# Differential attention: where the second exponential of the four small query tiles is taken

### What does this kernel compute?

```python
scores = softmax(energy / sqrt(D))               # two maps per head, causal
diff = scores[:, 0] - lam * scores[:, 1]
diff = softmax(where(causal, NEG, diff))         # the second exponential
att = einsum('bhqv,bvhd->bqhd', diff, v)
```

### What was edited?

For the units with t < 4, `shift` computes only a bias of one number per row, minus the maximum times the inverted sum. ACT then takes the exponential of the difference in place, with that bias and the inverted sum as scale, before PE transposes it. The copy of the transposed chunk out of PSUM is then a plain copy. The four large tiles stay as they were.

```diff
--- before.py
+++ after.py
@@ -78,6 +78,17 @@
 
 Q_AFTER = (1, 2)
 UB = 4
+EXP_FIRST = 4
+
+
+def early_weights(h, u):
+
+    return 4 * h + sum(t < EXP_FIRST for t in TILES[:u])
+
+
+def shifted(h, u):
+
+    return 4 * h + sum(t >= EXP_FIRST for t in TILES[:u])
 
 
 def score_banks(k):
@@ -253,6 +264,7 @@
             zsum = sba("zsum", [P, UB, 2])
             zrec = sba("zrec", [P, UB, 2])
             zlam = sba("zlam", [P, UB])
+            wbias = sba("wbias", [P, UB])
             unused = sba("unused", [P, 1])
             dmax = sba("dmax", [P, UB])
             exps_ = sba("exps_", [P, 2 * UB, S])
@@ -343,6 +355,8 @@
         s_zrec = sem("sums_inverted")
         s_dmax = sem("difference_max_ready")
         s_dif = sem("difference_ready")
+        s_bias = sem("weight_bias_ready")
+        s_wexp = sem("token_major_weights_ready")
         s_t = sem("chunk_transposed")
         s_pt = sem("chunk_bank_free")
         s_pv = sem("weighted_values_ready")
@@ -704,7 +718,16 @@
                         if c == 0:
 
                             act.wait_ge(s_pv, 8 * h + u + 1)
-                        act.activation(pT[u % 2][:, 4 * c * P:(4 * c + nb) * P], pbank(5 + (i0 + c) % 2)[:, 0:nb * P], ACT.Exp).then_inc(s_pt, 1)
+                        act.activation(pT[u % 2][:, 4 * c * P:(4 * c + nb) * P], pbank(5 + (i0 + c) % 2)[:, 0:nb * P],
+                                       ACT.Copy if t < EXP_FIRST else ACT.Exp).then_inc(s_pt, 1)
+
+                def weights_early(h, u):
+
+                    n = (TILES[u] + 1) * P
+                    if TILES[u] < EXP_FIRST:
+                        act.wait_ge(s_bias, early_weights(h, u) + 1)
+                        e0 = ex[u % UB][0][:, 0:n]
+                        act.activation(e0, e0, ACT.Exp, bias=wbias[:, u % UB:u % UB + 1], scale=zrec[:, u % UB, 0:1]).then_inc(s_wexp, 1)
 
                 def next_queries(h, hh, u, last):
                     qc = query_chunk_after(u, last)
@@ -726,6 +749,8 @@
                             weights(*v)
                         if u < 8 and (v := unit_at(h, hh, u, 2, first, last)):
                             exps(v[0], v[2], 0, v[3])
+                        if u < 9 and (v := unit_at(h, hh, u, -1, first, last)):
+                            weights_early(v[0], v[2])
                         if v := unit_at(h, hh, u, -2, first, last):
                             next_queries(*v)
                         if u == 2 and not first:
@@ -927,7 +952,10 @@
 
                     t = TILES[u]
                     i0 = (FIRST_LAST if last else FIRST)[u]
-                    pe.wait_ge(s_dif, 8 * h + u + 1)
+                    if t < EXP_FIRST:
+                        pe.wait_ge(s_wexp, early_weights(h, u) + 1)
+                    else:
+                        pe.wait_ge(s_dif, shifted(h, u) + 1)
                     for c in range(chunks_of(u)):
 
                         pe.wait_ge(s_pt, Q0CH + NCH * h + i0 + c + 1)
@@ -1229,7 +1257,16 @@
                     dve.tensor_tensor_reduce(out=e0, in0=e0, in1=e1, scale=1.0, scalar=LOWEST, op0=ALU.subtract, op1=ALU.max,
                                              accum_out=dmax[:, b:b + 1]).then_inc(s_dmax, 1)
 
+                def shift_early(h, u):
+
+                    b = u % UB
+                    dve.wait_ge(s_dmax, 8 * h + u + 1)
+                    dve.scalar_tensor_tensor(wbias[:, b:b + 1], dmax[:, b:b + 1], -1.0, zrec[:, b, 0:1], ALU.mult, ALU.mult).then_inc(s_bias, 1)
+
                 def shift(h, u):
+
+                    if TILES[u] < EXP_FIRST:
+                        return shift_early(h, u)
 
                     b, n = u % UB, (TILES[u] + 1) * P
                     e0 = ex[b][0][:, 0:n]
```

### Where does the old version spend its time?

The page is one execution under the profiler, slowest core; times in us unless marked ns, Lnnn a source line. Parts: engine busy times, 40 slices in busy tenths (PEclk is TensorE's granted clock), DMA queues, the critical chain, the costliest instruction groups (busy, mean ns, idle before and its releaser), DMA issues.

```text
span 857.4 us, 14582 instructions
## 1 busy us (share of the span) xinstructions
PE 680.7 (79%) x4824; PEld 576.8 (67%) x4824; DVE 620.3 (72%) x1531; ACT 482.8 (56%) x1132; POOL 373.0 (44%) x602
## 2 busy tenths in 40 slices
PE   5029999991757999999999999999996508999992
PEld 4029999980435666766667766666775408999992
DVE  5505766746687999999999999999976725566553
ACT  2205645630256878888888887887862303555540
POOL 1431122133344666766667676666640261212211
PEclk9999999995887999999999999999997558999997
DMA  9756446973000000000000000000000024653304
GB/s 264 181 184 223 160 135 222 221 232 100 0 0 1 1 2 1 1 2 1 2 1 2 1 2 1 1 2 1 2 2 0 16 98 143 207 178 134 132 11 159
DMA packets 47661, 64.86 MB, mean 76 GB/s; under 512 B 4214, under 2 KB 41082, under 8 KB 47600
## 3 DMA queue, kind: packets, MB, share of 16 engines
q1 hardware_dynamic: 43760, 55.78, 21.7%
q0 software_dynamic: 3840, 8.32, 2.8%
HBM read 47.37 MB, written 18.91 MB: 77 GB/s over the span
## 4 chain that ended last, share of the span: by engine, by line
PE 54%; DVE 16%; ACT 11%; issue 9%; DMA 6%; POOL 3%; SPq 1%; POOLq 0%; DVEq 0%
PE ps L961 8%; ACT exps_ L693 8%; PE ps L922 6%; DVE nmax L1217 5%; PE ps L846 5%; PE ps L845 5%; PE ps L847 5%; PE ps L827 5%; PE ps L828 5%; PE ps L829 5%; PE ps L936 4%; DMA dispatched<-zeros 3%; DVE exps_ L1237 2%; POOL dispatched L484 2%; ACT weightsT L707 2%
## 5 line engine op out<-in xcount | busy, mean ns | idle before, releaser
L693 ACT ACTIVATE exps_<-ps,nmax 128x1024 f32<-128x1024 f32 (+7 forms) x256 | 191.1, 747 | 47.4 <-DVE nmax L1217 46.5
L1217 DVE TENSOR_REDUCE nmax<-ps 128x1 f32<-128x1024 f32 (+7 forms) x256 | 190.7, 745 | 33.0 <-PE ps L923 33.0
L554 POOL TENSOR_SCALAR exps_<-exps_,zlam,zrec 128x1024 f32<-128x1024 f32 (+7 forms) x128 | 120.7, 943 | 118.2 <-DVE zrec L1223 116.4
L922 PE MATMUL ps<-kst,qst 128*128 128x512 f32 (+3 forms) x384 | 130.8, 406 | 24.6 <-ACT exps_ L693 23.6
L961 PE MATMUL ps<-weightsT,vst 128*32 128x128 f32 x1152 | 150.1, 276 | 0.0
L504 POOL DMA_INDIRECT xpert_rows_by_assignment<-ysb,place x48 | 51.7, 1077 | 202.6 <-ACT ysb L629 187.4
L1131 DVE SCALAR_TENSOR_TENSOR hlo<-ps,hhi 128x320 fp32r<-128x320 f32 x128 | 63.0, 492 | 92.6 <-ACT hhi L621 92.6
L961 PEld LDWEIGHTS ps<-weightsT,vst 128*32 128x32 f32 x1152 | 115.7, 110 | 20.3 <-issue 11.1
L621 ACT ACTIVATE hhi<-ps 128x320 fp32r<-128x320 f32 x128 | 56.0, 438 | 121.3 <-PE ps L829 121.3
L845 PE MATMUL ps<-w2hi,hhi 128*128 128x256 f32 x384 | 107.7, 281 | 0.0
L846 PE MATMUL ps<-w2lo,hhi 128*128 128x256 f32 x384 | 106.5, 277 | 0.0
(11 more groups left out here) (137 smaller groups left out, 1236.3 us busy)
## 6 DMA issues: line engine op xcount, KB each, us to landing
w1raw<-in_L_ffn_w SPq DMA_DIRECT2D x16, 1024.0 KB, 5.3
w2raw<-in_L_ffn_w SPq DMA_DIRECT2D x16, 1024.0 KB, 8.4
dispatched<-zeros SPq DMA_DIRECT2D x2, 2570.0 KB, 23.9
dsp<-dispatched SPq DMA_DIRECT2D x16, 257.0 KB, 5.2
rows<-xpert_rows_by_assignment SPq DMA_DIRECT2D x16, 256.0 KB, 5.4
dsp<-dispatched SPq DMA_DIRECT2D x16, 128.5 KB, 5.2
xpert_rows_by_assignment<-zeros SPq DMA_DIRECT2D x1, 2048.0 KB, 9.8
x<-in_L_attn_x SPq DMA_DIRECT2D x2, 512.0 KB, 4.1
```

The source lines that it names most:

```text
L554: pool.tensor_scalar(e1, e1, zlam[:, b:b + 1], zrec[:, b, 1:2], ALU.mult, ALU.mult).then_inc(s_scaled, 1)
L693: act.activation(ex[u % UB][s][:, 0:n], score_region(u, s)[:, 0:n], ACT.Exp, bias=nmax[:, u % UB, s:s + 1], scale=1.0, accum_out=zsum[:, u ...
L922: pe.matmul(o[:, a:b], q, keys, start=True, stop=(b < n))
L1217: dve.tensor_reduce(nmax[:, u % UB, s:s + 1], score_region(u, s)[:, 0:n], AX_X, ALU.max, negate=True).then_inc(s_nm, 1)
```

### How long did it take before?

| | |
|---|---|
| median of 3 runs | 857.82 us (857.72 to 858.61) |
| the profiled execution's own time | 859.26 us |
| its span in the trace | 857.4 us |
| attention heads, from one head's start to the next (PE, 450.47 to 473.77) | 23.3 us |
| busy in 440 to 480 us: PE, DVE, ACT, GpSimd | 36.96, 36.29, 32.08, 26.52 us |
| granted clock of TensorE in 300 to 640 us | 1.00 |

### What happened to the run time?

The edit cost 6.6% of the run time.

| | before | after |
|---|---|---|
| median | 858.22 us | 915.01 us |
| range of 4 runs each, on one chip | 857.72 to 858.84 us | 914.45 to 916.53 us |
| span of the profiled execution | 857.4 us | 914.7 us |
| DVE, ACT, PE busy in the span | 620.3, 482.8, 680.7 us | 602.2, 510.1, 702.0 us |

The ratio is 1.0664, with a 95% interval of 1.0646 to 1.0683. The change makes the kernel 56.8 us slower, 3.55 us for each of 16 heads. DVE did lose 18.1 us of work and ACT gained 27.3 us. PE ran the same instructions in 21.3 us more, which is a sign of its clock.

A forecast was written before the change was run, and what follows sets the result against it. The prediction took a chain of waits passing between PE, DVE and ACT to bound each head; roughly 3 us of delay, about three quarters taken back, left 0.6 to 0.8 us over 16 heads, 11 us slower: 869 us, range 852 to 883.

The forecast's parts named there:

- its direction: Whole kernel: slower, chance 0.74, against 0.18 for faster and 0.08 for within 0.2%.
- no engine alone sets the pace: Inside a head, PE, DVE and ACT are busy 37.0, 36.3 and 32.1 of 40 us; the wait chain passes between them.
- would make the transposes late: Small tiles: new exponential queues behind a large tile's; transposes 1.2 us later at 512 columns, 0.5 us at 128.
- The four delays: Later transposes at the four small tiles: roughly 3 us a head, on PE, mostly where it is on the chain.
- the two middle tiles: The 256- and 384-column tiles: their transposes' delays were taken to lie between 0.5 and 1.2 us.
- idle time of PE and DVE's gain would take back about three quarters: Per head: PE idle time elsewhere and DVE's 1.5 us absorb most of roughly 3 us, leaving 0.6 to 0.8 us.
- DVE's gain: Small-tile passes, at most 2.1 us a head, replaced by 128x1 operations of about 0.15 us: at most 1.5 us gained.
- the sum: Roughly 3 us a head of delay, about three quarters taken back; 0.6 to 0.8 us net, 16 heads: 11 us slower.
- priced by the copies out of PSUM: Four new exponentials on ACT: 0.27 us at the narrowest, 0.59 us at the widest, about 1.7 us a head.
- The rival forecast: PE's queue has slack at small tiles, ACT's large exponentials start sooner: 0.7 us a head, about 847 us; faster 0.18.

### Why was the prediction wrong, though its direction held?

The main cause of the 56.8 us lost is that TensorE waits for the new exponential: 53.2 us, the fall of its clock in these waits included. With its result written where nothing reads it, and the transposes started as soon as the bias was ready (which leaves the second softmax of the small tiles out), the kernel took 860.9 us in place of 915.0, while ACT did the same work. The transposes had waited for one DVE operation; now they wait for a bias on DVE, then for ACT's queue, then for ACT's exponential.

The 56.8 us come apart in three steps, each a difference of two kernels, both taken against the kernel before on their own chip:

| step | us |
|---|---|
| DVE's passes over the small tiles gone, no early exponential (849.1 against 857.5) | -8.4 |
| 64 exponentials added on ACT, not awaited (-8.4 to +3.6) | +12.0 |
| TensorE waits for them (+3.6 to +56.8) | +53.2 |

Point by point:

- The prediction held that no engine alone sets the pace, and that was right. Taking 20.8 us off DVE's busy time alone (620.3 to 599.5) gave 8.4 us of time, so it is on the chain for part of a head.
- It held that the new exponential, queued on ACT behind a large tile's exponential, would make the transposes late, and that was right: in the mean the new exponential began 1.40 us after the bias was done. Moving it ahead of the large tile's exponential, and the bias ahead of the large tile's row maximum, brought the time to 873.4 us.
- The four delays were put at about 3 us a head, 48 us in all. They were 3.8 us a head, 61 us in all (means over 16 heads: 0.9, 1.2, 0.2 and 1.6 us at 128, 256, 384 and 512 columns, counted from DVE's operation). The term was a fifth too small, and the two middle tiles did not lie between the others as was taken.
- **The step that failed is the next one: that idle time of PE and DVE's gain would take back about three quarters, and leave 11 us.** TensorE's wait cost 53.2 us. As filling TensorE's gaps gave back 12.2 us with its clock, some 41 of the 61 us of delay were passed on, an estimate from these differences: idle time took back a third at most. DVE's gain, 8.4 us alone, was used up by the 12.0 us that ACT's added work cost where nobody waited for it, for which the sum had no term. By the lists, the engines wait for one another in a round: late transposes make the products with the values late, then the scores, the row maxima, and the first exponentials that stand ahead of the next early one. The trace agrees: DVE's row maxima waited 84.4 us for scores (33.0 before). PE's busy share of 92% (36.96 of 40 us) was no measure of slack for such a delay.
- The clock was missing from the sum. The longer gaps took the granted clock from 1.00 to a mean of 0.95 over the heads. With the gaps filled by spare transposes it was 1.00 and the time 901.9 us: about 12 of the 53 us.
- The exponential was priced by the copies out of PSUM, 0.27 to 0.59 us, or 1.7 us a head. It took 0.49 to 0.81 us, 42 us in all (64 at a median of 0.66), or 2.6 us a head, and that is what the transposes behind it wait for.
- DVE's gain was put at no more than 1.5 us a head. Its busy time fell by 18.1 us, 1.1 us a head. The rival forecast, a gain to 847 us, is about what the saving gives alone (849.1 us, with no early exponential at all): it needed transposes that wait for nothing new, and an ACT without the added work.

The Trainium skill, "Perfetto Trace Analysis", section "Optimizing Scalar/DVE Operations", says that offloading work to Scalar may make sense where DVE is saturated, and that instructions of an unsaturated engine can still cause bubbles on others. Both are seen here: the relief of DVE is worth 8.4 us alone, TensorE's wait costs 53.2 us.

Open is how the 12 us of ACT's added work come about. With the exponentials added but not awaited, TensorE waited 36.5 us for the first exponentials, against 23.6 us without them, and DVE's subtractions took 108.6 us in sum, against 100.4; no run takes this apart further. Open too is how the 41 us of an earlier place divide between DVE's queue and ACT's.

### What carries over to other kernels?

Before work is moved to an engine with idle time, look at what stands ahead of it in that engine's queue at that moment, and at who waits for the result; an earlier place in the two queues was worth 41 us here, the added work itself 12 us. Where several engines hand work round in a loop, count a delay as passed on unless a row shows the slack that takes it up; here about two thirds of it were. A gap on TensorE is also priced by the clock that may follow it, here about 12 us.

### What did the runs show of the hardware that was not expected?

An exponential on ACT that reads SBUF, with scale and bias from memory, took 0.20 to 0.22 us more than a copy from PSUM of the same width, at 128, 256, 384 and 512 columns alike (490, 624, 696 and 805 ns against 272, 403, 492 and 594 ns). So it is a cost per instruction, not per column. The first exponentials, which read PSUM with a bias from memory and also sum their rows, took 369, 477, 576 and 713 ns there, 0.07 to 0.12 us more than the copies; how much of the rest is the source and how much the second operand was not separated. The Trainium skill, "VectorE: DVE Perf Modes", section "The TRN2 errata — SBUF-src ops pay a fixed extra latency per instruction", gives ScalarE 224 cycles plus the columns from SBUF and 172 from PSUM at 1.2 GHz, an estimate of 0.04 us between the two sources. The rows agree that the cost is fixed per instruction; their 0.20 to 0.22 us holds the two operands too, so no run here shows the 0.04 us by itself.

The granted clock fell to its lower level in the middle of a busy stage: TensorE's busy time had been 0.72 us of 2 us, and the 2 us after that 1.81 us, before the clock went to 0.50. After another stretch with 0.65 of 2 us busy, 34 us later, it stayed at 1.00, so one such stretch alone does not tell when it falls. With the gaps filled it stayed at 1.00 through the heads, and the kernel took 12.2 us less.
